# Attention probabilities transposed by VectorE and DMAs through device memory instead of by TensorE

**Trace summary.** How to read it: one execution, slowest core, us unless ns; L and a number is a source line. 1 busy time by engine, 2 the same in 40 slices (tenths; PEclk the granted TensorE clock), 3 DMA queues, 4 the chain that set the end, 5 groups by cost and what they waited for, 6 DMA issues and landing times.

```text
span 1102.1 us, 17681 instructions
## 1 busy us (share of the span) xinstructions
PE 1057.7 (96%) x5680; PEld 865.3 (79%) x5680; DVE 861.5 (78%) x1327; ACT 475.9 (43%) x993; POOL 507.9 (46%) x539
## 2 busy tenths in 40 slices
PE   4999999999999999999999999999999999999993
PEld 3778888888878888788888888788887888888772
DVE  5787787868877697877878688876978678799985
ACT  2264333543355422643335533544226433365542
POOL 7575225642176322742256431762327431654544
PEclk8999999999999999999999999999999999999997
DMA  7011010201011020210102010110202011110001
GB/s 234 20 38 50 29 39 20 86 0 48 19 48 57 0 67 0 64 40 29 38 19 86 0 48 19 48 57 0 67 0 78 27 29 38 42 64 11 10 21 38
DMA packets 31849, 44.77 MB, mean 41 GB/s; under 512 B 4048, under 2 KB 12496, under 8 KB 31824
## 3 DMA queue, kind: packets, MB, share of 16 engines
q1 hardware_dynamic: 31824, 44.46, 13.5%
HBM read 42.35 MB, written 2.10 MB: 40 GB/s over the span
## 4 chain that ended last, share of the span: by engine, by line
PE 77%; DVE 16%; issue 3%; POOL 1%; ACT 1%; DMA 0%; DVEq 0%; POOLq 0%; SPq 0%; ACTq 0%
PE ps_s L530 16%; PE ps_r L599 15%; PE ps_r L572 9%; PE ps_o L584 6%; PE ps_s L560 5%; PE ps_s L558 5%; PE ps_s L559 5%; PE ps_o L586 5%; PE ps_o L585 5%; DVE qT_lo L961 3%; DVE pT_lo L983 2%; DVE w_piece L1021 2%; DVE rope_b L950 1%; PE ps_s L562 1%; DVE rope_b L949 1%
## 5 line engine op out<-in xcount | busy, mean ns | idle before, releaser
L824 POOL TENSOR_SCALAR probs_mem<-probs_mem,row_inv 128x128 f32<-128x128 f32 (+7 forms) x256 | 207.1, 819 | 222.6 <-DVE row_inv L978 212.1
L712 ACT CAST pT_hi<-ps_r 128x512 fp32r<-128x512 f32 x288 | 164.1, 591 | 266.8 <-PE ps_r L572 266.5
L983 DVE TENSOR_TENSOR pT_lo<-ps_r,pT_hi 128x512 fp32r<-128x512 f32 x288 | 193.1, 684 | 86.4 <-ACT pT_hi L712 85.9
L815 POOL TENSOR_TENSOR rope_a<-rope_a,rope_b 128x1024 f32<-128x1024 f32 (+1 forms) x48 | 98.7, 2057 | 299.1 <-DVE rope_b L950 298.9
L706 ACT ACTIVATE probs_mem<-ps_s,neg_max 128x384 f32<-128x384 f32 (+5 forms) x192 | 163.2, 852 | 120.3 <-DVE neg_max L972 119.3
L972 DVE TENSOR_REDUCE neg_max<-ps_s 128x1 f32<-128x640 f32 (+5 forms) x160 | 164.6, 1029 | 37.0 <-PE ps_s L562 37.0
L572 PE MATMUL ps_r<-eye_f,probs_mem 128*128 128x128 f32 x1152 | 164.2, 273 | 0.4 <-POOL probs_mem L824 0.4
L572 PEld LDWEIGHTS ps_r<-eye_f,probs_mem 128*128 128x128 f32 x1152 | 135.9, 140 | 25.4 <-POOL probs_mem L824 1.5
L584 PE MATMUL ps_o<-pT_hi,v_hi 128*128 128x512 f32 x288 | 128.5, 446 | 5.0 <-DVE pT_lo L983 4.1
L530 PE MATMUL ps_s<-xT_hi,wqkv_hi 128*128 128x512 f32 x384 | 124.5, 405 | 1.2 <-DVE xT_lo L921 1.1
L558 PE MATMUL ps_s<-kT_hi,qT_hi 128*128 128x512 f32 (+1 forms) x320 | 123.5, 386 | 0.0
(11 more groups left out here) (107 smaller groups left out, 1816.5 us busy)
## 6 DMA issues: line engine op xcount, KB each, us to landing
w_piece<-in_L_ffn_weight_dram SPq DMA_DIRECT2D x56, 256.0 KB, 2.7
stage<-in_L_attn_wq_dram SPq DMA_DIRECT2D x32, 256.0 KB, 2.5
stage<-in_L_attn_wo_dram SPq DMA_DIRECT2D x64, 128.0 KB, 2.7
stage<-in_L_attn_wk_dram SPq DMA_DIRECT2D x32, 64.0 KB, 2.3
stage<-in_L_attn_wv_dram SPq DMA_DIRECT2D x32, 64.0 KB, 2.5
x_late<-in_L_attn_x_dram SPq DMA_DIRECT2D x1, 2048.0 KB, 8.5
out_dram<-stage SPq DMA_DIRECT2D x8, 256.0 KB, 2.0
probs_mem<-in_L_attn_x_dram SPq DMA_DIRECT2D x1, 1024.0 KB, 6.4
```

The costliest lines, as they stand in the source:

```text
L824: nc.gpsimd.tensor_scalar(p, p, row_inv[:, c:c + 1], 1.0, ALU.mult, ALU.mult).then_inc(probs_ready, 1)
L983: nc.vector.tensor_tensor(pT_lo[:, p, :], ps_r[:, banks["E", b][0], :], pT_hi[:, p, :].bitcast(F32), ALU.subtract).then_inc(pT_lo_done, 1)
```

**Starting point.**

- time, median of 3 runs: 1105.29 us (1105.22 to 1106.6)
- span of the profiled execution: 1102.1 us
- TensorE (PE) busy: 1057.7 us, 96%
- its weight loads (PEld): 865.3 us, 79%
- VectorE (DVE) busy: 861.5 us, 78%
- GpSimd (POOL) busy: 507.9 us, 46%
- ScalarE (ACT) busy: 475.9 us, 43%
- moved by DMA: 44.77 MB: 42.35 MB read, 2.10 MB written
- chain that ended last: PE 77%, DVE 16%, issue 3%

**Reference program.**

```python
# x: 1 x 1024 x 512; wq, wo: 512 x 4096, 4096 x 512; wk, wv: 512 x 1024; weight: 512 x 512
def attn(x):                       # head_dim 128, 4 query heads to a key/value head
    q, k = rope(x @ wq), rope(x @ wk)
    scores = q @ k.T / sqrt(128) + causal_mask
    return softmax(scores) @ (x @ wv) @ wo          # heads side by side ahead of wo
def ffn(x):                        # 4-bit grid, scale per token and per group of 128 weights
    return quant_per_token(clip(x, -3, 3)) @ quant_per_group(weight).T + bias
x = x + layernorm(attn(layernorm(x)))
x = x + layernorm(ffn(layernorm(x)))
```

**Patch.** The exponentials are no longer divided by their row sum. ScalarE writes them in an order with the keys split into four quarters of 32 columns in each block; VectorE transposes each 32x32 square in place (D); four DMAs for each unit store them to a buffer in device memory, one for each quarter of the partitions, and one DMA for each tile loads the transposed probabilities from there (R of the DMA list). ScalarE then makes the high part and GpSimd the low part of each block, from SBUF. The inverse of the row sums goes to device memory and comes back broadcast to all partitions (I, J), and VectorE multiplies the output of a tile by it, out of PSUM (O). Around that, the high parts of wqkv and wo move from GpSimd to ScalarE, the low part of the output from VectorE to GpSimd, TensorE has two output banks and two ring banks instead of one and three, its stages S run further ahead of O and across groups, and the ffn's weights are quantised in one go in the last group. A group has 24 units: a unit is one head, or two for short tiles, of a query tile.

```diff
-            def transpose_probs(banks, g, b):
...
-                for h in range(REP):
-                    last = nc.tensor.transpose(ps_r[:, s, h * P:(h + 1) * P], probs(t, h, 1, j, j + 1)[:, 0, :],
-                                               eye_f[:, :])
...
+                to = prob_unit(u).rearrange("p (c h j k) -> p h j c k", c=QUADS, h=heads, k=QUAD)
...
+                    src = ps_s[:, s, at:at + (t + 1) * P].rearrange("p (j c k) -> p j c k", c=QUADS, k=QUAD)
+                    nc.scalar.activation(to[:, i], src, ACT.Exp, bias=neg_max[:, c:c + 1],
                                          accum_out=row_sum[:, c:c + 1]).then_inc(exp_done, 1)
...
+            def turn(g, u, nxt):
+                dve.wait_ge(exp_done, upto(HU, g + nxt, heads_before(u)))
+                nc.vector.transpose(prob_unit(u), prob_unit(u)).then_inc(prob_turned, 1)
...
+            def save_turned(G, u):
+                t, h0, heads = UNITS[u]
+                run = heads * (t + 1) * QUAD
+                held(pT_loaded[t % 2], 16 * upto(HALF_TILES, G - 1, t // 2 + 1))
+                sp.wait_ge(prob_turned, NU * G + u + 1)
+                for a in range(QUADS):
+                    src = prob_unit(u)[a * QUAD:(a + 1) * QUAD].rearrange("k (c x) -> k c x", c=QUADS)
+                    dst = turned[t].rearrange("(c k) a x -> a k c x", c=QUADS)[a]
+                    at = h0 * (t + 1) * QUAD
+                    sp.dma_start(dst[:, :, at:at + run], src).then_inc(turned_saved[u % PROB_BUFS], 16)
+
+            def load_pT(G, t):
...
+                sp.dma_start(dst, turned[t].rearrange("p a x -> p (a x)")).then_inc(pT_loaded[t % 2], 16)
...
+                nc.scalar.copy(by_quad(pT_hi[:, b % HI_BUFS, :]), pT_block(b).bitcast(F32)).then_inc(pT_hi_done, 1)
...
+            def low_probs(g, b, nxt):
+                pool.wait_ge(pT_hi_done, NB * (g + nxt) + b + 1)
+                block = pT_block(b)
+                nc.gpsimd.tensor_tensor(block, block.bitcast(F32), by_quad(pT_hi[:, b % HI_BUFS, :]).bitcast(F32),
+                                        ALU.subtract).then_inc(pT_lo_done, 1)
...
+            def scale_out(g, t, nxt):
...
+                nc.vector.tensor_tensor(o_sb[:, :].rearrange("p (h a q) -> p h a q", a=QUADS, h=REP), src, inv,
+                                        ALU.mult).then_inc(o_scaled, 1)
```

The TensorE list of the loop, before and after:

```diff
     ("TensorE", "body"): """
-        P5 E0 U1 S5 E1 O0 S6 E2 O1 S7 O2 E3 S8 E4 W0 E5 S9 O3 S10 E6 O4 E7 S11 O5 S12 W1 O6 E8 E9
...
+        S13 S14 O5 O6 S15 O7 S16 W1 O8 S17 O9 S18 O10 S19 W2 S20 O11 O12 O13 S21 O14 S22 O15 O16 O17 S23 P0'
+        O18 O19 O20 W3 O21 O22 P1' O23 O24 O25 P2' O26 O27 O28 P3' O29 U0' O30 O31 W4 S0' S1' O32 O33 S2'
+        P4' W5 S3' S4' O34 O35 S5' S6' W6 S7' P5' W7 O0' U1' O1' O2' S8' S9' O3' S10' O4' S11' S12' W0'""",
```

More of the change, by code:

```diff
@@ L54 @@
 FIRST_BLOCK = [BLOCKS.index((t, 0)) for t in range(TILES)] + [NB]
-RING = 3
 SLOTS = 2
[L57 to L64, removed]
+RING = 2
+OUT_BANKS = 2
+HI_BUFS = 3
+PROB_BUFS = 3
+QUADS = 4
+QUAD = P // QUADS
+UNITS = [(t, h, 2) for t in range(KT) for h in range(0, REP, 2)] + [(t, h, 1) for t in range(KT, TILES) for h in range(REP)]
 NU = len(UNITS)
-FIRST_LONG = [u[0] for u in UNITS].index(KT)
+FIRST_UNIT = [[u[0] for u in UNITS].index(t) for t in range(TILES)] + [NU]
+FIRST_LONG = FIRST_UNIT[KT]
 HU = TILES * REP
-PROBS_AT = [0, 1, 3, 6, 10, 0, 8, 0]
-PROBS_BLOCKS = 2 * TILES - 1
+PT_AT = [8, 0, 9, 2, 10, 0, 8, 0]
+PT_BLOCKS = 15
 PAIRS = 6
@@ L155 @@
+    ("DMA", "last"): """
+        w0 l0 I3 D12 I4 D13 D14 R4 J3 D15 D16 R5 I5 D17 J4 D18 D19 R6 J5 I6 D20 D21 J6 D22 D23 R7 I7 J7 s0
+        s1 s2 s3 s4 s5 s6 s7""",
 }
@@ L159, with tiles_over, widths, scores_at @@
              for i, (kind, n, _) in enumerate(s for s in STAGES["VectorE", "last"] if s[0] in "ace")}
-LAST_OF_TILE = {FIRST_BLOCK[t + 1] - 1: t for t in range(TILES)}
+def tiles_over(t):
+    mine = range(PT_AT[t], PT_AT[t] + t + 1)
+    over = [s for s in range(TILES) if s == t or (PT_AT[s] < mine.stop and mine.start < PT_AT[s] + s + 1)]
+    earlier = [s for s in over if s < t]
+    return (earlier[-1], 0) if earlier else (over[-1], -1)
+def widths(t):
+    width = (t + 1) * P
+    cuts = [0, BANK - P, width] if t == KT else list(range(0, width, BANK)) + [width]
+    return list(zip(cuts, cuts[1:]))
+def scores_at(t):
+    return P if t == KT else 0
 def bank_uses(step, stages, ring, slot):
@@ L167, in bank_uses @@
     for kind, n, nxt in stages:
-        if kind in "NEWXGH" or (kind == "S" and n < RING_UNITS):
+        if kind in "NWXGH":
             uses, count = ring, RING
@@ L184, in plan @@
 def plan():
-    ring_uses = sum(kind == "N" or (kind == "S" and n < RING_UNITS) for kind, n, _ in STAGES["TensorE", "first"])
-    slot_uses = sum(kind == "P" or (kind == "S" and n >= RING_UNITS) for kind, n, _ in STAGES["TensorE", "first"])
+    ring_uses = sum(kind in "NW" for kind, n, _ in STAGES["TensorE", "first"])
+    slot_uses = sum(kind in "PS" for kind, n, _ in STAGES["TensorE", "first"])
     ring = [None] * (RING + -ring_uses % RING)
@@ L191, in plan @@
     first = bank_uses(-1, STAGES["TensorE", "first"], ring, slot)
+    early = sum(kind == "W" for kind, n, _ in STAGES["TensorE", "first"])
+    ring[-RING:] = [("W", n % TILES, n // TILES) for n in range(early - RING, early)]
     body = bank_uses(0, STAGES["TensorE", "body"], ring, slot)
@@ L223, in shape_constants, with sandwich_kernel @@
     cos, sin = rope_tables()
[L224 to L230, removed]
+    return {"cos": cos, "sin": sin, "causal": causal, "eye": np.eye(P, dtype=np.float32)}
+def sandwich_kernel(nc, x, wq, wk, wv, wo, ffn_w, ffn_b, cos, sin, causal, eye, out):
     in_first, in_body, in_last = plan()
@@ L241, in sem @@
             return ctx.enter_context(nc.semaphore(name))
+        turned = [nc.dram_tensor(f"turned{t}", [P, QUADS, REP * (t + 1) * QUAD], F32, kind="Internal").ap() for t in range(TILES)]
+        inverses = nc.dram_tensor("inverses", [2, P * REP], F32, kind="Internal").ap()
         cos_t = sb("cos_t", [P, SEQ])
@@ L356, in sandwich_kernel @@
         exp_done = sem("exp_done")
-        inv_done = sem("inv_done")
-        probs_ready = sem("probs_ready")
-        pT_done = sem("pT_done")
+        prob_turned = sem("prob_turned")
+        turned_saved = [sem(f"turned_saved{i}") for i in range(PROB_BUFS)]
+        pT_loaded = [sem("even_pT_loaded"), sem("odd_pT_loaded")]
         pT_hi_done = sem("pT_hi_done")
         pT_lo_done = sem("pT_lo_done")
+        inv_done = sem("inv_done")
+        inv_saved = [sem("even_inv_saved"), sem("odd_inv_saved")]
+        inv_loaded = [sem("even_inv_loaded"), sem("odd_inv_loaded")]
         pv_done = sem("pv_done")
+        o_scaled = sem("o_scaled")
         oT_hi_done = sem("oT_hi_done")
@@ L406, in heads_before, with apart, prob_unit, pT_block @@
         def heads_before(u):
-            t, h0, heads, _ = UNITS[u]
+            t, h0, heads = UNITS[u]
             return REP * t + h0 + heads
+        def apart(u):
+            return 2 * P if UNITS[u][0] < 2 else BANK
+        def prob_unit(u):
+            t, h0, heads = UNITS[u]
+            return prob[:, u % PROB_BUFS, 0:heads * (t + 1) * P]
+        def pT_block(b):
+            t, j = BLOCKS[b]
+            whole = pT[:, PT_AT[t] * QW:(PT_AT[t] + t + 1) * QW]
+            return whole.rearrange("p (a j q) -> p a j q", a=QUADS * REP, j=t + 1)[:, :, j, :]
+        def by_quad(ap):
+            return ap.rearrange("p (a q) -> p a q", q=QUAD)
+        def columns_of(t):
+            c = REP * t % 16
+            return slice(c, c + REP)
         def bank_freed(before, g):
@@ L433, in _, with held @@
         def _(sp):
+            def held(semaphore, value):
+                sp.wait_ge(semaphore, value)
+                sp.sem_inc(sp_turns, 1)
             def load_qkv(G, kt):
-                n = CHUNKS * G + kt
-                if not (isinstance(G, int) and n < 2):
-                    sp.wait_ge(stage_free, n - 1)
+                sp.wait_ge(stage_free, upto(CHUNKS, G, kt - 1))
                 rows = slice(kt * P, (kt + 1) * P)
@@ L473, in _ @@
-            sp.dma_start(thr[:, :], thresholds).then_inc(thresholds_loaded, 16)
-            sp.dma_start(half_step[:, :], half_steps).then_inc(thresholds_loaded, 16)
-            for kt in range(2, KT):
-                load_qkv(0, kt)
-            sp.dma_start(w_whole, ffn_w.rearrange("(r p) (k i) -> p r k i", p=P, k=KT)).then_inc(w_whole_loaded, 16)
-            for h in range(REP):
-                load_wo(0, h)
-            with sp.Fori(0, KV_HEADS - 1) as g:
-                for kind, n, nxt in STAGES["DMA", "body"]:
-                    if kind == "K":
-                        load_qkv(g + 1, n)
-                    elif kind == "L":
-                        load_wo(g + 1, n)
-                    elif kind == "Q":
-                        load_piece(g, n)
@@ L489, in _ @@
-            sp.wait_ge(proj_done, PAIRS * KV_HEADS)
```

(142 more changed lines are left out.)

452 lines of the change are left out of this document (189 added, 263 removed).

**Outcome.** Change in run time: +9.2%.

The changed kernel takes 1207.44 us (median of 4 runs, 1204.85 to 1210.35) against 1105.26 us: 1.0924 times as long, 95% interval 1.09 to 1.0947. The profiled execution spans 1208.5 us.

A forecast was written before the change was run, and what follows sets the result against it. TensorE was taken to bound the kernel: 1102 - 164 = 938 us without the transposes, plus 8 x 5.5 us of stalls = 982, plus a few for quantising and start: 988 us, range 942 to 1085.

The forecast's parts named there:

- TensorE bounds the kernel: Middle stretch of the kernel before: TensorE busy 129.17 of 130 us at full granted clock.
- The transposes were put at 164.2 us: On TensorE: the change takes away 1152 transposes of the probabilities, 164.2 us, and gives it nothing new.
- the floor is 938 us: Whole kernel: 1102 - 164 = 938 us, about 105 us for each of the eight groups.
- VectorE was put at 85 us a group and GpSimd at 82: Per group: VectorE with 32x32 transposes 85 us, GpSimd with low parts, rope and splits 82 us; both fit, little slack.
- The DMAs were put at 85 of a group's 105 us: DMA queue, per group: some 25 MB at near 300 GB/s when busy, 85 us of the 105.
- the stalls of TensorE at 5 to 6 us: Per group: four resources at 80% in fixed orders and three probability buffers stall TensorE, 8 x 5.5 us in all.
- The quantising in the last group and the longer start: Last group and start: quantising moved there and a longer start add a few us, 982 to 988 us.
- The path to slower that was named: Each unit's four stores cost SyncE and queue 0.9 us each, queue full; group 130 us, kernel 1138 us; slower 0.14.
- Its half on SyncE's issues: In the path to slower: the four stores of each unit cost SyncE 0.9 us each.
- Only three probability buffers: In the groups: one reason, with four resources at 80% in fixed orders, for TensorE stalls of 5 to 6 us a group.

**Why the prediction was wrong.**

The forecast was 988 us, a gain of 117, and the kernel took 1207 us, a loss of 102. The main cause of the loss is the round trip of the probabilities through device memory: its bytes fill the one DMA queue where the long tiles pass, stores and loads land too late, and TensorE, which had been idle for 5.8 us in seven groups, is idle for 105.8 us there and runs at the lower clock for a while after its stalls. With most of these bytes taken away in the loop (the loads of seven of the eight query tiles cut to a quarter, three of four of their stores to 16 bytes a partition), and issues, orders and engine work kept, the kernel took 1111.7 us instead of 1207.4: 95.8 of the 102.2 us that the change had cost.

That time is still above the forecast and its range, so the queue alone is not why the forecast failed. By the figures below, the 220 us between forecast and time are, as an estimate, 90 for stalls beyond those forecast and the clock behind them (100 us of new idle time against 44, and 34), 58 for transposes that were worth less than put down (106 us against 164), and 73 for the start and the tail (65 us longer where 6 were put down, though transposes worth 14 us had gone there).

- That TensorE bounds the kernel where the change acts was right for the kernel before (891.5 of 897.3 us busy in seven groups).
- The transposes were put at 164.2 us in an engine that is never idle, so that the floor is 938 us. The mechanism was right and the term mis-sized. The 164.2 us are the busy time of instructions that overlap; one transpose lasts 272 ns, but in a run of them one begins 108 ns after the other. From before to the run with the lightened round trip TensorE's busy time in seven groups fell from 891.5 to 799.1 us, at granted clocks of 1.00 and 0.99: 92.4 us for 1008 transposes, 92 ns each, or 106 us for all 1152. With three in four of them left out of the kernel before, its TensorE was busy for 88 ns less for each, and the kernel took 52.7 us less. The Trainium skill, in "TensorE: Matmul & The Clock Gate", section "Part 4: PE-mode transpose", puts a 128x128 bf16 transpose in one kernel at about 275 ns. The trace agrees with that as a duration (272 ns, in float32), and not as what a transpose takes from the engine.
- VectorE was put at 85 us a group and GpSimd at 82, so that both fit: right. One group of the change, of 132.7 us, shows 86.45 and 82.77 us.
- The DMAs were put at 85 of a group's 105 us, and the stalls of TensorE at 5 to 6 us. The rate was right (296 GB/s while busy) and the busy time too (0.60 of 134.1 us is 80 us a group); the step from there to so small a stall was the one that failed. An average says when the bytes fit, not when they land. The traffic is not spread over the group: the queue is 0.91 busy in one tenth of it and idle in another. In the stall that the trace was read for, the four stores of 112 KB issued right behind a 1.5 MB load landed 6.5 to 8.2 us after their issue, the last of them 1.3 us after the load. The stall was put at 5.5 us a group; TensorE's idle time is 105.8 / 7 = 15.1 us. The Trainium skill, in "DMA: Bandwidth & Descriptors", section "Queues, rings and completion order", says that a DMA engine takes the descriptors of a ring in order, and does not promise that they finish so; the trace fits both: the stores behind the load take 6.5 to 8.2 us where such stores have a median of 3.6 us over the run, and the first of them land at 534.0 us, ahead of the load at 535.9 us.
- What the prediction lacked: the clock. After a stall of 5.95 us the same matmuls took 0.63 us instead of 0.39, the half level of the clock, and in seven groups the granted clock was 0.95, against 0.99 with the lightened trip. The same 3717 matmuls were busy for 832.7 us there instead of 799.1, 33.6 us more. (As an estimate, 0.95 of 938.5 us and 0.99 of 842.1 us are 94 and 17 us at half clock; half of the difference is 38 us.) So the groups' account is 897.3 - 92.4 (transposes) + 100.0 (idle) + 33.6 (clock) = 938.5 us.
- The quantising in the last group and the longer start were to add a few us: mis-sized. The start grew by 16.9 us and the tail by 48.3 us. With the quantising left out the tail fell by 16.6 us and the kernel by 10.8. With the long tiles' trip lightened alone the tail stayed at 190.1 us; with both, and seven eighths of the late 2 MB load of x left out, it was 163.1 us. About 20 us of the tail are not explained, and nothing was tried on the start.
- The path to slower that was named, SyncE and the queue at 130 us a group, came near: a group took 134.1 us. That is in part luck: it reckoned 105 us and 25 of stalls, and the runs show 115.0 us (128.2 less 13.2 for transposes), 14.3 of new idle time and 4.8 for the clock; its 1138 us for the kernel are 69 too few. Its half on SyncE's issues is not what the runs show for the bulk: with all 96 stores of a group still issued, but most of their bytes gone, a group took 120.3 us. Whether SyncE's order (a store held back behind a load that waits for its own stores) makes part of the rest was not tried.
- "Only three probability buffers" was named as a reason for stalls: a fourth buffer changed nothing (1206.3 us). ScalarE's wait for the stores fell by 84.9 us, and that for the loads grew by 62.4.

Had TensorE never starved, and had start and tail stayed as they were, the change would have been worth some 100 to 125 us (88 to 108 ns for each of 1152 transposes; an estimate). With most of the bytes gone it still took 1111.7 us, against 1105.3 before.

**What to carry to other kernels.**

Size work on a pipelined engine by the step from one start to the next, not by durations or their sum. When work leaves the bounding engine for a trip through memory, put the bytes against the queue in the stretch where they fall, not over the whole loop, and look at what large load stands ahead of each small store in the same queue. Count a stall of the matrix engine with the lower clock that follows it: here 100 us of stalls cost 34 us more.

**What the runs showed of the hardware.**

Some of VectorE's short operations on SBUF were much longer while GpSimd worked there. Timeline of the kernel after, rows of VectorE and GpSimd:

```profile
1098.09 1.10 DVE L1068 TENSOR_SCALAR rounded<-tokens 128x512 bf16<-128x512 f32 x3
...
1109.73 1.57 POOL L876 TENSOR_TENSOR pT<-pT,pT_hi 128x512 fp32r<-128x512 f32 x1 [0.90 <-ACT pT_hi L778]
...
1110.19 4.25 DVE L1068 TENSOR_SCALAR rounded<-tokens 128x512 bf16<-128x512 f32 x3
...
1111.26 1.47 POOL L881 TENSOR_TENSOR oT_lo<-o_sb,oT_hi 128x512 fp32r<-128x512 f32 x1
```

The same three operations take 1.10 us with GpSimd idle and 4.25 us beside its subtractions; over the kernel one takes 856 ns instead of 536 before. The Trainium skill, in "SBUF — State Buffer", section "SBUF: two separate sides", has GpSimd and some operations of VectorE share a pair of ports that one of them holds for a whole instruction. The trace agrees: VectorE's three then take about as long as three of GpSimd's (1.45 to 1.57 us each). Whether it makes the tail longer, where VectorE is busy for 157.29 of 190.00 us, is not shown: no run took it away by itself.
